# Norms ahead of the MLPs from a transposed sum with Ln and Exp roots, in a four-layer transformer kernel on eight cores

**Profile.** How to read it: one execution, slowest core, us unless ns; L and a number is a source line. 1 busy time by engine, 2 the same in 40 slices (tenths; PEclk the granted TensorE clock), 3 DMA queues, 4 the chain that set the end, 5 groups by cost and what they waited for, 6 DMA issues and landing times.

```text
span 64.1 us, 1326 instructions; the slowest of 8 cores (62.2 to 64.1 us)
## 1 busy us (share of the span) xinstructions
PE 57.0 (89%) x513; PEld 41.8 (65%) x513; DVE 27.4 (43%) x80; ACT 36.9 (58%) x85; POOL 12.4 (19%) x41
## 2 busy tenths in 40 slices
PE   5979999999999977898979999999979999958950
PEld 1237756996679665774954598969854596716940
DVE  2733456801560435454538960450018930113520
ACT  0596081778967726905528096997488096940810
POOL 6109205430023303530473000000300000030000
PEclk9999999999999999999999999999999999999999
DMA  0945397999980000000000000000000000000001
GB/s 0 190 52 162 35 306 169 289 318 292 309 322 26 0 0 0 0 5 5 0 0 0 10 0 0 0 10 0 0 0 0 0 0 0 10 0 0 0 0 41
DMA packets 2376, 4.09 MB, mean 64 GB/s; under 512 B 449, under 2 KB 1218, under 8 KB 2370
## 3 DMA queue, kind: packets, MB, share of 16 engines
q1 hardware_dynamic: 2016, 3.91, 21.8%
q10 hardware_dynamic: 290, 0.09, 0.7%
q0 software_dynamic: 64, 0.01, 0.3%
HBM read 3.94 MB, written 0.07 MB: 63 GB/s over the span
## 4 chain that ended last, share of the span: by engine, by line
PE 56%; issue 19%; DVE 8%; ACT 7%; POOL 3%; ACTq 2%; POOLq 1%; DVEq 0%
PE psum L688 52%; PE psum L710 3%; POOL rstd L328 3%; ACT L398 2%; DVE hT L590 1%; DVE xhat L561 1%; DVE bn L536 1%; POOLq L94 1%; ACTq L395 1%; ACT q_head L413 1%; ACT exp_kT L482 1%; ACT hs L493 1%; ACTq L393 1%; ACTq L392 1%; DVE mv L556 1%
## 5 line engine op out<-in xcount | busy, mean ns | idle before, releaser
L398 ACT ACT_TABLE_LOAD x11 | 14.1, 1283 | 2.4 <-issue 2.3
L688 PE MATMUL psum<-const-bfloat16-1.0 128*128 128x512 bf16 x32 | 10.8, 440 | 1.2 <-PEq L1040 0.8
L328 POOL TENSOR_TENSOR rstd<-base,minus_half 128x1 f32<-128x1 f32 x6 | 3.3, 558 | 31.3 <-DVE base L529 22.1
L619 DVE TENSOR_REDUCE neg_max<-psum 128x4 fp32r<-128x512 f32 x12 | 7.5, 684 | 1.4 <-PE psum L688 1.4
L688 PEld LDWEIGHTS psum<-ident_r,neg_max 128*128 128x128 f32 x48 | 5.8, 189 | 2.2 <-DVE neg_max L619 1.5
L406 ACT ACTIVATE probsT<-psum 128x512 f32<-128x512 f32 x8 | 4.4, 601 | 3.6 <-PE psum L688 3.6
L688 PE MATMUL psum<-ident_r,neg_max 128*128 128x128 f32 x48 | 6.4, 281 | 0.0
L688 PEld LDWEIGHTS psum<-const-bfloat16-1.0 128*128 128x128 bf16 x32 | 3.3, 108 | 4.0 <-issue 1.9
L688 PE MATMUL psum<-hT,w 128*128 128x128 f32 x30 | 4.7, 295 | 0.2
L688 PEld LDWEIGHTS psum<-hT,w 128*128 128x128 f32 x30 | 4.0, 200 | 0.9 <-DVE hT L590 0.9
L688 PE MATMUL psum<-q_head,k_full 32*128 32x512 f32 x24 | 4.1, 647 | 0.3
(11 more groups left out here) (148 smaller groups left out, 105.3 us busy)
## 6 DMA issues: line engine op xcount, KB each, us to landing
w<-weights SPq DMA_DIRECT2D x3, 512.0 KB, 8.6
w<-weights SPq DMA_DIRECT2D x3, 256.0 KB, 5.8
w<-weights SPq DMA_DIRECT2D x2, 384.0 KB, 7.8
w<-weights SPq DMA_DIRECT2D x1, 320.0 KB, 4.0
w<-weights SPq DMA_DIRECT2D x1, 128.0 KB, 2.5
w<-weights SPq DMA_DIRECT2D x1, 96.0 KB, 4.2
const<-constants SPq DMA_DIRECT2D x1, 72.0 KB, 6.0
const<-constants ACTq DMA_DIRECT2D x1, 68.0 KB, 3.5
```

What stands on the lines that cost most here:

```text
L328: nc.gpsimd.tensor_tensor(rstd[:, :], base[:, :], minus_half[:, :], ALU.pow).then_inc(rstd_ready, 1)
L398: nc.scalar.preload_act_table_set(functions)
L619: nc.vector.tensor_reduce(neg_max[:, r, :], bank(r, BANK).rearrange("p (i k) -> p i k", i=NI), AX.X, ALU.max, negate=True)\
L688: return nc.tensor.matmul(out, lhsT, rhs, start=start, stop=stop)
```

**Timings so far.**

| what | value |
|---|---|
| time, median of 3 runs | 65.87 us (65.2 to 66.28) |
| time of the profiled execution | 65.87 us |
| span of its slowest core | 64.1 us (all cores 62.2 to 64.1) |
| mean granted TensorE clock | 1.0 (0.997 on core 0) |
| TensorE matmul busy | 57.0 us, 89% of the span |
| ScalarE busy | 36.9 us, of which 14.1 us are 11 table loads |
| VectorE busy | 27.4 us |
| GpSimd busy | 12.4 us |
| chain that ended last | TensorE 56%, issue 19%, VectorE 8%, ScalarE 7%, GpSimd 3% |

**Reference program.**

```python
# layer 0: adaLN, grouped attention, MLP with exact gelu
x = x + g1 * attn(ln(x) * (1 + sc1) + sh1)
x = x + g2 * (gelu((ln(x) * (1 + sc2) + sh2) @ w1.T + b1) @ w2.T)    # + bias, inside g2
# layer 1: linear attention; softmax of q over features, of k over tokens
xn = ln(x) * norm_g + norm_b
y = q_softmax @ (k_softmax.T @ v)                # per head
x = x + gate * (silu(ln(y) * (1 + scale) + shift) @ out_W + out_b)
# layer 2: attention and an MLP with gelu, both behind a modulated layer norm
x = x + attn(mod_a(ln(x))) @ wo + bo
x = x + gelu(mod_m(ln(x)) @ w1 + b1) @ w2 + b2
# layer 3: RMS norm, modulated; masked attention; gated MLP
x = x + attn(rms(x) * scale + shift)
h = (rms(x) * scale + shift) @ w1.T + b1
x = x + (silu(h[:512]) * h[512:]) @ w2.T + b2
```

**Change tried.** For the norms ahead of the MLPs ("0m", "2m", "3m") the sum after attention is formed a second time, transposed: x (centred, for a layer norm) and att times wo (its rows centred) are added in one bank with features on the partitions. ScalarE squares that bank, a product with ones sums the squares over the features and leaves the variance on every partition, and ScalarE takes Ln and then Exp with scale -0.5 of it. VectorE multiplies the sum by the root and the gain and adds the shift. No statistics, no transpose, no copy of x and no Sqrt table stand there any more.

The residual sum ahead of the MLP is not written to x: TensorE adds x, the biases and att times wo into bank 4, and the down products add to it. In layers 0 and 2 this stands between the up and the down products, in layer 3 ahead of the up products. The up products go to two banks, two chunks in each, onto biases put there by products with the identity; gelu, and layer 3's multiplication, take a pair of chunks at a time. Layer 3's shift goes through the weights in eight products of 16 columns in layer 2's MLP, and its scale is applied to the activations.

In layer 1 the first norm's centred x is turned without waiting for the root, the root is spread by a product, and the shift goes through the weights; products of ones are taken out there, and the conditions of layers 1 and 2 move behind the first products. keep_warm products are taken out ahead of the MLPs.

```diff
         xhat = sb("xhat", [T, D])
         hT = sb("hT", [D, T])
         xcT = sb("xcT", [D, T])
+        w_stats = sb("w_stats", [128, 6])
+        w_mean = sb("w_mean", [128, 2])
...
             root("1a")
             pool.wait_ge(cnd_ready, 1)
             modulation("1s", 0, 1, "gs1", "bs1")
+            root("1s")
             modulation("2a", 3, 2, "g2a", "b2a")
-            root("1s")
             root("2a")
...
-                if norm in ACT_ROOTS:
-                    act.wait_ge(var_ready, norm_no(norm))
-                    if norm == ACT_ROOTS[0]:
-                        act.wait_ge(eps_made, 1)
-                    nc.scalar.activation(std[:, :], mv[:, 1:2], ACT.Sqrt, bias=eps_col[:, :]).then_inc(std_ready, 1)
+
+            def squares(which):
+                act.wait_ge(xcT_done, SPREAD_SUMS.index(which) + 1)
+                nc.scalar.activation(sqT[:, :], bank(turn_bank(which)), ACT.Square).then_inc(sqT_ready, 1)
+                if which == "3m":
+                    act.wait_ge(mod_ready, mod_no(which))
+                    n = NORMS.index(which)
+                    nc.scalar.activation(xT_gain[:, :], bank(turn_bank(which)), ACT.Copy, scale=mod_a[:, n:n + 1]).then_inc(xT_gain_ready, 1)
+
+            def roots(which):
+
+                m = SPREAD_SUMS.index(which)
+                if m == 0:
+                    act.wait_ge(eps_made, 1)
+                act.wait_ge(var_done, m + 1)
+                if which == "3m":
+                    nc.scalar.activation(log_var[:, :], bank(VAR_BANK), ACT.Ln).then_inc(log_var_ready, 1)
+                else:
+                    nc.scalar.activation(log_var[:, :], bank(VAR_BANK), ACT.Ln, scale=1.0 / D, bias=eps_col[:, :]).then_inc(log_var_ready, 1)
+                act.wait_ge(log_var_ready, m + 1)
+                nc.scalar.activation(rT[:, :], log_var[:, :], ACT.Exp, scale=-0.5).then_inc(rT_ready, 1)
...
-                act.wait_ge(turned, norm_no(which))
-                nc.scalar.activation(xcT[:, :], bank(turn_bank(which)), ACT.Copy).then_inc(xcT_ready, 1)
+                act.wait_ge(turned, turn_no(which))
+                gain = vcol("g1") if which == "1a" else 1.0
+                nc.scalar.activation(xcT[:, :], bank(turn_bank(which)), ACT.Copy, scale=gain).then_inc(xcT_ready, 1)
 
             def gelu(layer):
-                m = (0, 2).index(layer)
-                for c in range(FC):
-                    act.wait_ge(up_done, FC * m + c + 1)
-                    nc.scalar.activation(hid[:, c, :], bank(c), ACT.Gelu, bias=vcol(f"bup{layer}", c)).then_inc(hid_ready, 1)
+                m = MLPS.index(layer)
+                for p in range(FC // 2):
+                    act.wait_ge(up_done, FC * m + 2 * p + 2)
+                    nc.scalar.activation(pair(hid, p), bank(PAIR_BANKS[p], 2 * T), ACT.Gelu).then_inc(hid_ready, 1)
...
-            table("sqrt_and_others")
-            copy_x("out", 0, "0m")
+            squares("0m")
+            roots("0m")
             table("gelu_and_others")
+            gelu(0)
             act.wait_ge(c_done, 1)
             nc.scalar.activation(c_b[:, :], bank(6), ACT.Copy).then_inc(c_copied, 1)
-            gelu(0)
+            table("natural_log_exp_and_others")
+            copy_turned("1a")
             copy_x("down", 0, "1a")
-            table("natural_log_exp_and_others")
...
-            table("sqrt_and_others")
-            copy_x("out", 2, "2m")
+            squares("2m")
+            roots("2m")
             table("gelu_and_others")
             gelu(2)
             copy_x("down", 2, "3a")
             copy_turned("3a")
             table("natural_log_exp_and_others")
             attention(3)
+            squares("3m")
+            roots("3m")
             table("silu_and_others")
-            copy_x("out", 3, "3m")
+            act.wait_ge(bias3_ready, 1)
             for c in range(FC):
-                act.wait_ge(up_done, 2 * FC + c + 1)
-                nc.scalar.activation(silu[:, c, :], bank(c), ACT.Silu, bias=vcol("bup3", c)).then_inc(silu_ready, 1)
+                act.wait_ge(up_done, 2 * FC + 2 * (c // 2) + 2)
+                nc.scalar.activation(silu[:, c, :], chunk_of(PAIR_BANKS, c), ACT.Silu, bias=bias3[:, c:c + 1]).then_inc(silu_ready, 1)
             copy_x("down", 3, None)
...
-                if which in MCOL:
+                n = NORMS.index(which)
+                if which == "3m":
+                    dve.wait_ge(xT_gain_ready, 1)
+                    dve.wait_ge(rT_ready, SPREAD_SUMS.index(which) + 1)
+                    nc.vector.scalar_tensor_tensor(hT[:, :], rT[:, :], 1.0 / (EPS3 * float(D) ** 0.5), xT_gain[:, :], ALU.min, ALU.mult)\
+                        .then_inc(hT_ready, 1)
+                    return
+                if which in SPREAD_SUMS:
                     if which == "2m":
-                        dve.wait_ge(turned, norm_no(which))
-                        link(nc.vector.tensor_copy(xcT[:, :], bank(turn_bank(which))))
-                    else:
-                        dve.wait_ge(xcT_ready, ("2a", "3a").index(which) + 1)
-                    dve.wait_ge(spread, list(MCOL).index(which) + 1)
+                        dve.wait_ge(mod_ready, mod_no(which))
+                    dve.wait_ge(rT_ready, SPREAD_SUMS.index(which) + 1)
+                    link(nc.vector.scalar_tensor_tensor(xT_gain[:, :], bank(turn_bank(which)), mod_a[:, n:n + 1], rT[:, :], ALU.mult, ALU.mult))
+                    nc.vector.tensor_scalar(hT[:, :], xT_gain[:, :], mod_b[:, n:n + 1], None, ALU.add).then_inc(hT_ready, 1)
+                    return
+                if which in SPREAD:
+                    dve.wait_ge(xcT_ready, spread_no(which))
+                    dve.wait_ge(spread, spread_no(which))
                     nc.vector.tensor_tensor(hT[:, :], bank(spread_bank(which)), xcT[:, :], ALU.mult).then_inc(hT_ready, 1)
                     return
...
+            def centre(dst, src):
+
+                link(nc.vector.bn_stats(w_stats[:, :], src))
+                link(nc.vector.bn_aggr(w_mean[:, :], w_stats[:, :]))
+                return nc.vector.tensor_scalar(dst, src, w_mean[:, 0:1], None, ALU.subtract)
...
                         .then_inc(max_ready, 1)
+                if layer == 0:
+                    nc.vector.tensor_scalar(xhat[:, :], x[:, :], mv[:, 0:1], None, ALU.subtract).then_inc(xc_ready, 1)
+                    dve.wait_ge(gated_ready, 1)
+                    centre(w_out0c[:, :], w_out0[:, :]).then_inc(w_centred, 1)
+                    dve.wait_ge(rows_loaded, 16)
+                    centre(row_o2c[:, :], row("bo2")).then_inc(row_centred, 1)
                 if layer == 2:
-                    fold("2m", "up2")
                     fold("3a", "q3")
...
-            normalise_sum("out", 0, "0m")
+            n = NORMS.index("0m")
+            dve.wait_ge(cond_done, 2)
+            nc.vector.tensor_tensor(mod_b[:, n:n + 1], bank(SHIFT_BANK, 1, 0), vcol("bshift0m"), ALU.add)
+            nc.vector.tensor_scalar(mod_a[:, n:n + 1], bank(SHIFT_BANK, 1, T), vcol("bscale0m"), 1.0, ALU.add, ALU.add).then_inc(mod0m_ready, 1)
+            dve.wait_ge(mod0m_ready, 1)
             modulate("0m")
+            wait_weights(dve, "o2")
+            centre(w_out2c[:, :], wcol("o2")).then_inc(w_centred, 1)
...
-            dve.wait_ge(cond_done, 3)
-            conditions(bank(6, BANK), "bcond1", 0, 4).then_inc(cnd_ready, 1)
             dve.wait_ge(exp_kT_ready, 1)
             link(nc.vector.reciprocal(k_inv[:, :], k_sum[:, :]), (lin_done, 6))
             dve.wait_ge(more_const_loaded, 16)
             nc.vector.scalar_tensor_tensor(context[:, :], bank(6), k_inv[:, :], const_of("blocks"), ALU.mult, ALU.mult)\
                 .then_inc(context_ready, 1)
+            dve.wait_ge(cond_done, 3)
+            conditions(bank(7, BANK), "bcond1", 0, 4).then_inc(cnd_ready, 1)
...
+            dve.wait_ge(shift3_done, 1)
+            nc.vector.tensor_tensor(bias3[:, :], bank(SHIFT_BANK, 2 * FC * SHIFT_N).rearrange("p (n t) -> p n t", t=SHIFT_N)[:, :, 0],
+                                    vec[:, VCOL["bup3"].start:VCOL["bgated3"].stop], ALU.add).then_inc(bias3_ready, 1)
             normalise_sum("down", 2, "3a")
             modulate("3a")
             attention(3)
-            normalise_sum("out", 3, "3m")
             modulate("3m")
-            for c in range(FC):
-                dve.wait_ge(gated_done, c + 1)
-                dve.wait_ge(silu_ready, c + 1)
-                nc.vector.scalar_tensor_tensor(hid[:, c, :], bank(GATED[c]), vcol("bgated3", c), silu[:, c, :], ALU.add, ALU.mult)\
-                    .then_inc(hid_ready, 1)
+            for p in range(FC // 2):
+                dve.wait_ge(gated_done, 2 * p + 2)
+                dve.wait_ge(silu_ready, 2 * p + 2)
+                nc.vector.tensor_tensor(pair(hid, p), bank(GATED_BANKS[p], 2 * T), pair(silu, p), ALU.mult).then_inc(hid_ready, 1)
...
+
+            def biases_of(columns, banks, pairs):
+
```

(229 more changed lines are left out.)

39 lines of the change are left out of this document (12 added, 27 removed).

**Effect.** Run time went up by 2.8%.

The changed kernel takes 67.95 us (median of 12 runs, 66.64 to 68.42) against 65.52 us (median of 12, 64.7 to 66.46) for the kernel before. The ratio is 1.028, with a 95% interval of 1.019 to 1.037: slower by about 1.8 us, where 66.2 us was forecast; whether it is more than 2% slower the interval leaves open. The ratio is smaller than the quotient of the two medians because it leaves out runs over 1.5% above the fastest of their kernel, and so rests on two runs of the changed kernel (66.64 and 67.34 us) and six of the one before.

What follows compares the result with a forecast made beforehand. The prediction took each core as one serial chain, each stage decided by its last wait. Layer terms +1.1, +0.45, -0.15 and -0.8 gave +0.6 us, shaded to +0.35, hence 66.2 us, range 64.9 to 67.3.

Steps and rivals of the forecast that it cites:

- layer 2 +1.1: Layer 2's MLP: loses 1.1 us, about 0.5 from eight bias products ahead of up, 0.6 from four residual products.
- layer 0 +0.45: Layer 0's MLP: 0.15 us gained in the root, 0.6 lost to residual and c product ahead of down.
- layer 1 -0.15: Layer 1's norm: 0.45 us gained (2.2 instead of 2.64), 0.3 given back to cond1 and its VectorE step.
- layer 3 -0.8: Layer 3, att's end to up products: 3.38 us becomes about 2.4, of which 0.8 counts as gain.
- no gain: Layer 2, att to first up product: new route with hand-overs about 2.8 us, against 2.70 before.
- 0.8 is kept: Layer 3: the silu table load ends later than its first input, so 0.8 us of the gain stays.
- The step from +0.6 down to +0.35: Whole sum: shaded from +0.6 to +0.35 us, since bias products may be quicker than the one row measured.
- The rival: Layers 0 and 2 lose nothing if 16-column weight loads and residual hide; about 64.8 us, no separate chance given.

**Why the prediction was wrong: products placed between up and down, and pairs in layer 3.**

The forecast was 66.2 us (64.9 to 67.3), within 2% of the kernel before; measured were 67.95 us against 65.52, at a ratio of 1.028 (1.019 to 1.037), slower. Along the chain from layer 0's att to the last copy, +0.6 us was summed up and +1.95 measured.

The main cause is shown. Each of layers 0 and 2 now has four float32 products between its up and its down products: x, two biases and att times wo in layer 2, and x, one bias, att times wo and a product of c in layer 0. TensorE takes them in order, at 0.22 us each, and the stretch from the first up product to the sum grew from 2.25 to 2.98 us. With that alone done to the kernel before, the stretches took 2.99 and 2.98 us, the chain was 1.46 us longer, and the time 1.028 (1.021 to 1.034) of the kernel before. This is three quarters of the +1.95 us. The rest is what else was lost, about 1.36 us, less the 0.87 us that layer 3's norm gained.

Point by point, the forecast had layer 2 +1.1, layer 0 +0.45, layer 1 -0.15 and layer 3 -0.8, a sum of +0.6 us; measured were +1.46, +0.82, 0 and -0.33, a sum of 1.95. It had the mechanism of the largest losses right, but every layer came out worse than its term, and in layer 3 the named cause was wrong:

- The products between up and down were to cost 0.6 us of their 0.88 in layer 2, and 0.6 in layer 0. This mechanism was right and its size too small: 0.74 and 0.73 us. Four products cost 0.88, and only the 0.15 us or so for which TensorE stood idle there before could be set against it.
- The up products of layer 2 would wait about 0.5 us for the eight 16-column products, which take layer 3's shift through the weights. They waited 0.43 us: sixteen weight loads took 1.89 us, 0.12 us apiece, while those of 128-column products behind them came every 0.11 us. The Trainium skill, "TensorE: Matmul & The Clock Gate", section "LDWEIGHTS (loading the stationary operand)", has a load's time grow with the columns of the weights alone, 128 / 1.2 = 107 ns here; the trace agrees, at 0.11 to 0.12 us for weights that all have 128 columns.
- In layer 2 the new route from att to hT was counted at about 2.8 us, "no gain". It took 2.98 against 2.63 for the old one, a loss of 0.35: its seven operations took 2.55 us, a little under the 2.65 counted, but the hand-overs between them 0.43 instead of 0.15. With the new products out of the way, att to up took 3.04 us, still 0.35 more than before. In layer 0 the route was to save 0.15 and cost 0.09.
- Layer 1 would gain 0.15 net. The norm gained 0.28 (2.34 us instead of 2.62) instead of 0.45: behind GpSimd's root there stand the spread product of 0.49, the multiplication of 0.29 and 0.20 of hand-overs. And 0.28 was given back ahead of y, where the conditions now stand. The net was nil.
- In layer 3 "0.8 is kept". The norm gained 0.87 us (about 1.0 was counted), but 0.54 of it was given back behind it. The forecast blamed a late silu table load, and that step fails: with the chunks taken singly again and the load still ending 0.85 us after the first up product, the tail was 3.06 us as before. The loss lies in the pairs and the order of products that goes with them. The third silu waits for the fourth gate product (0.16 us by its row), the last multiplication ends 2.8 us after the first up product instead of 2.5, and then two chunks of down products are left instead of one, 0.22 us more.
- The step from +0.6 down to +0.35 rested on the 16-column products being quicker than their one row. They were not.
- The rival, that all of TensorE's new work hides behind Ln, Exp and gelu (64.8 us), failed too. Even with the new work out of the way and the pairs in layer 3 undone, the kernel was 1.004 (0.992 to 1.016) of the one before.

What the change meant to save was real and partly came: a table load less in each of layers 0 and 2, no transpose, and 0.87 us in layer 3. Two table loads did stand on the chain of the kernel before, and the forecast has no word of them:

```profile
40.03 1.28 ACT L398 ACT_TABLE_LOAD   x1
...
40.47 0.49 PE L688 MATMUL psum<-w,att 128*128 128x128 f32 x2
...
41.33 0.28 ACT L443 ACTIVATE x<-psum 128x128 f32<-128x128 f32 x1
...
41.71 0.29 DVE L542 TENSOR_SCALAR xhat<-x,mv 128x128 f32<-128x128 f32 x1 [0.20 <-ACT x L443]
...
42.75 0.29 DVE L576 TENSOR_TENSOR hT<-psum,xcT 128x128 f32<-128x128 f32 x1
...
55.00 1.28 ACT L398 ACT_TABLE_LOAD   x1
...
55.44 0.49 PE L688 MATMUL psum<-w,att 128*128 128x128 f32 x2
...
56.30 0.28 ACT L438 ACTIVATE square<-psum 128x128 f32<-128x128 f32 x1
```

In layer 2 the out product is done at 40.96, but the copy of x starts at 41.33, as the Sqrt load ends at 41.31, and xhat waits 0.20 us for the copy. In layer 3 the out product is done at 55.93, and square starts at 56.30, as the Silu load ends at 56.28: about 0.33 of the 0.87 us, by an estimate from these rows; the rest lies in the old route over GpSimd's root, the normalisation and the transpose. In the changed kernel no load stands there. Layer 0's Sqrt load cost nothing: the root there waited for the statistics. The Gelu load of layer 2 still ends before its first input (44.62 and 45.28 us). In layer 3 silu begins 1.30 us after its load did, and the load 0.01 us after Exp ended. The Trainium skill, "ScalarE: Activation LUTs", section "What ACT_TABLE_LOAD costs", gives about 1283 ns for a load and 1380 ns of drain beside it; the trace agrees on the first (1283 ns mean) and shows none of the second.

Two things stay open. With the 16-column products left out and nothing in their place, layer 2's up products began 0.22 us after hT instead of 0.05; two waits of TensorE's sequencer stand there in the trace, and no run tests them. With the residual products there, it was 0.05 again. And the 0.2 us left in layers 0 and 2 with the new products moved away (2.45 us from up to sum against 2.25) are the pairs' by the rows, as gelu starts 0.75 us after the up products instead of 0.52, but no run undoes the pairs there.

**What to carry to other kernels.**

Work taken off the chain on one engine has to go into a gap of the engine that gets it. Before moving products, list what that in-order engine issues between the two operations whose distance sets the stage, multiply by its pace (here 0.22 us for a 128 by 128 by 128 float32 product), and subtract only the idle time that the rows show there. When two blocks compete for one gap, test them together, as either edit alone may look worthless. Taking chunks in pairs saves instructions on the consumer, but a chunk can then wait for its partner and the last step has two chunks to do; in layer 3 pairs, with their order of products, cost 0.54 us.

**What the runs showed of the hardware that was not expected.**

- A stage that no edit touches is repeatable to 0.03 us over cores, runs and kernels (layer 2 from its first product to att took 7.47 or 7.48 us on every core of every trace), while the start up to layer 0's att runs from 13.9 to 17.1 us. A difference of 0.2 us can thus be read from the stages of one trace, while the medians of four runs could not show it.
- The one exception is a core whose clock falls. In the kernel with the residual products moved early and the 16-column products left out, core 0 had TensorE idle for 2.2 us ahead of layer 0's out product. Its granted clock, 1.0 until then, was 0.60 on the mean from 17 to 18 us and 0.50 (1.2 GHz) from 18 to 20, and att to up took 4.28 us instead of 3.11.
- A float32 product with 16 moving columns takes as long to issue as one with 128: two weight loads of 0.11 to 0.12 us.
- A silu table load that held the first silu back to 0.86 us after the first up product, instead of 0.53 before, cost nothing: four silus, done in 1.15 us, caught up with gate products that come every 0.22 to 0.44 us.
